# Loading the lags through GpSimd's queue, and half of the Toeplitz rows and a quarter of x ahead of the weights

### Which function is being tuned?

```python
# u: (8, 256, 128) float32
q, k, v = (einsum("bld,ed->bel", u, W) + b for W, b in (Wq, bq), (Wk, bk), (Wv, bv))
k = irfft(rfft(ssm_k_kernel, 512) * rfft(k, 512))[..., :256] + ssm_k_D[:, None] * k
# 16 heads of 8 channels: all 8 x 8 products of k and v in each head
kv = kq * vv
y = irfft(rfft(kv, 512) * rfft(ssm_kernel, 512))[..., :256] + kv * D[:, None]
y = (q5 * y).sum(axis=1)                       # back to (8, 128, 256)
x = layernorm(u + y.T @ Wo.T + bo)
h = silu(x @ w1.T * s1) * (x @ w2.T * s2)      # 128 -> 512, ternary weights times a scale
h = gelu(h @ h1.T * t1); h = gelu(h @ h2.T * t2)   # 512 -> 512
out = layernorm(x + h @ w3.T * s3)             # 512 -> 128
```

### What does the change do?

GpSimd's queue issues the loads of `dcol` and `lags` and, once GpSimd itself has made the sum, the store to `lags_out`; ScalarE's queue did all three, the store after its third `xrev`. SyncE waits for the stored lags ahead of the weights, not behind them: it issues the first two parts of `toep`, x of chunk 0, the four parts of the weights, the other two parts of `toep`, and x of chunks 1 to 3.

```diff
--- before.py
+++ after.py
@@ -342,19 +342,28 @@
                 sp.dma_start(t[:], a[name]).then_inc(loaded["small"], 16)
             for t, name in ((bo, "bo"), (s3_row, "s3_row")):
                 sp.dma_start(t[:], a[name].partition_broadcast(P)).then_inc(loaded["small"], 16)
+            def inputs(c):
+
+                full(sp, ("fwd", c, 0))
+                full(sp, ("fwd", c, 1))
+                sp.dma_start(tiles(c), a["x"][c]).then_inc(loaded[f"x{c}"], 16)
+
+            def toeplitz(i):
+
+                rows = bass.AP(tensor=lags_out, offset=QH * i * (P - 1 + L), ap=[[1, P], [P - 1 + L, QH], [1, L]])
+                sp.dma_start(toep[:, QH * i:QH * (i + 1)], rows).then_inc(loaded[f"toep{i}"], 16)
+
+            sp.wait_ge(lags_stored, 16)
+            toeplitz(0)
+            toeplitz(1)
+            inputs(0)
             for i in range(SEGS):
                 sp.dma_start(w[:, i * SEG:(i + 1) * SEG], a["w"][:, i * SEG:(i + 1) * SEG])\
                     .then_inc(loaded[f"w{i}"], 16)
-
-            sp.wait_ge(lags_stored, 16)
-            for i in range(4):
-                rows = bass.AP(tensor=lags_out, offset=QH * i * (P - 1 + L), ap=[[1, P], [P - 1 + L, QH], [1, L]])
-                sp.dma_start(toep[:, QH * i:QH * (i + 1)], rows).then_inc(loaded[f"toep{i}"], 16)
-            for c in range(CHUNKS):
-
-                full(sp, ("fwd", c, 0))
-                full(sp, ("fwd", c, 1))
-                sp.dma_start(tiles(c), a["x"][c]).then_inc(loaded[f"x{c}"], 16)
+            toeplitz(2)
+            toeplitz(3)
+            for c in range(1, CHUNKS):
+                inputs(c)
             for u in [s[1] for s in dve_steps if s[0] == "nrm1"]:
                 c, lo, hi = UNITS[u]
                 sp.wait_ge(norm1_ready, norm1_tiles(u))
@@ -365,6 +374,8 @@
         @block.gpsimd
         def _(pool):
             g = nc.gpsimd
+            g.dma_start(dcol[:], a["dd"]).then_inc(loaded["lags"], 16)
+            g.dma_start(lags[:, P - 1:], a["lags"]).then_inc(loaded["lags"], 16)
             g.memset(ident[:], 0.0).then_inc(const_ready, 1)
             g.memset(ones[:], 1.0).then_inc(const_ready, 1)
             g.memset(halves[:], -0.5).then_inc(const_ready, 1)
@@ -375,6 +386,8 @@
 
             pool.wait_ge(loaded["lags"], 32)
             g.tensor_tensor(lags[:, P - 1:P], lags[:, P - 1:P], dcol[:], ALU.add).then_inc(lags_ready, 1)
+            pool.wait_ge(lags_ready, 1)
+            g.dma_start(lags_out.ap(), lags[:]).then_inc(lags_stored, 16)
 
             def inverse_root(which, n, lo, hi, c, sems):
                 mv_ready, mv_count, veps_ready, rstd_ready = sems
@@ -438,8 +451,6 @@
         def _(act):
             act.dma_start(wqkv[:], a["wqkv"]).then_inc(loaded["wqkv"], 16)
             act.dma_start(bqkv[:], a["bqkv"].partition_broadcast(P)).then_inc(loaded["bqkv"], 16)
-            act.dma_start(lags[:, P - 1:], a["lags"]).then_inc(loaded["lags"], 16)
-            act.dma_start(dcol[:], a["dd"]).then_inc(loaded["lags"], 16)
             act.dma_start(kd[P - 32:, :], a["kd"]).then_inc(loaded["kd"], 16)
 
             for s in act_steps:
@@ -462,9 +473,6 @@
                     lo, hi = XT_PIECES[s[1]]
                     act.wait_ge(loaded[f"xT{s[1]}"], 16)
                     nc.scalar.activation(xTb[:, lo:hi, :], xT[:, lo:hi, ::-1], ACT.Copy).then_inc(back_ready, 1)
-                    if s[1] == 2:
-                        act.wait_ge(lags_ready, 1)
-                        act.dma_start(lags_out.ap(), lags[:]).then_inc(lags_stored, 16)
                 elif s[0] == "k2":
                     c = s[1]
                     src = full(act, ("inv", c, 1))
```

### Where does the old version spend its time?

One profiled execution on the slowest core, in us unless ns is written; L12 is line 12 of the kernel. 1 busy time (PEld: TensorE's weight loads), 2 busy tenths in 40 slices (PEclk: granted clock), 3 DMA queues, 4 the chain that ended last, 5 costly groups with the idle time before them and its releaser, 6 DMA issues.

```text
span 173.6 us, 2519 instructions
## 1 busy us (share of the span) xinstructions
PE 163.6 (94%) x790; PEld 132.5 (76%) x790; DVE 124.6 (72%) x258; ACT 99.3 (57%) x163; POOL 79.8 (46%) x88
## 2 busy tenths in 40 slices
PE   6899995999999999999999999999999999999970
PEld 3677573757888875888888888888888888899960
DVE  1349988999999997992636989673489976341651
ACT  2360699011105319655469985768999987773320
POOL 2007699989989994990200542204008620000222
PEclk9999999999999999999999999999999999999999
DMA  4999971002000000000000000010000100000021
GB/s 126 339 327 398 332 266 60 0 2 62 0 0 0 4 0 2 0 4 0 2 0 0 4 0 0 0 60 0 0 0 6 62 0 0 0 4 0 0 93 35
DMA packets 6159, 9.49 MB, mean 55 GB/s; under 512 B 833, under 2 KB 4225, under 8 KB 6145
## 3 DMA queue, kind: packets, MB, share of 16 engines
q1 hardware_dynamic: 5712, 8.86, 14.9%
q10 hardware_dynamic: 432, 0.45, 0.8%
HBM read 8.23 MB, written 1.07 MB: 54 GB/s over the span
## 4 chain that ended last, share of the span: by engine, by line
PE 74%; DMA 7%; DVE 5%; POOL 4%; issue 3%; ACT 2%; ACTq 1%; POOLq 0%; DVEq 0%
PE psum L841 44%; PE psum L801 12%; PE psum L800 6%; POOL xs_b L405 3%; DMA tok<-in_x 3%; DMA kd<-in_kd 3%; PE psum L788 3%; DVE prod_a L597 2%; PE psum L877 2%; PE psum L775 2%; PE psum L817 2%; DVE xs_a L597 1%; DVE tok L624 1%; PE psum L809 1%; PE psum L885 1%
## 5 line engine op out<-in xcount | busy, mean ns | idle before, releaser
L841 PE MATMUL psum<-hidden,wr 128*128 128x512 f32 (+1 forms) x312 | 67.7, 372 | 0.0
L841 PEld LDWEIGHTS psum<-hidden,wr 128*128 128x128 f32 x312 | 54.2, 188 | 9.7
L656 DVE TENSOR_TENSOR hidden<-ring,hidden 128x512 fp32r<-128x512 f32 x36 | 27.0, 763 | 23.4 <-ACT hidden L543 23.4
L523 ACT ACTIVATE ring<-psum,scales 128x512 f32<-128x512 f32 x44 | 29.8, 687 | 18.8 <-PE psum L841 18.4
L543 ACT ACTIVATE hidden<-ring 128x512 fp32r<-128x512 f32 x44 | 26.7, 630 | 2.7 <-DVE ring L650 2.2
L417 POOL TENSOR_TENSOR kv<-tok,k 128x512 f32<-128x512 f32 x16 | 16.7, 1066 | 18.9 <-PE psum L801 16.5
L616 DVE TENSOR_REDUCE y<-qy 128x64 f32<-128x512 f32 x32 | 20.7, 670 | 0.1
L607 DVE TENSOR_TENSOR qy<-psum,tok 128x512 f32<-128x512 f32 x32 | 20.7, 674 | 0.0
L423 POOL TENSOR_TENSOR hidden<-ring,hidden 128x512 fp32r<-128x512 f32 x8 | 11.8, 1483 | 18.7 <-ACT hidden L543 18.7
L383 POOL TENSOR_SCALAR rstd<-mv 128x4 f32<-128x4 f32 (+1 forms) x9 | 2.5, 273 | 36.6 <-DVE mv L689 29.9
L801 PE MATMUL psum<-kv,toep 128*128 128x256 f32 x64 | 19.0, 379 | 0.0
(11 more groups left out here) (92 smaller groups left out, 238.0 us busy)
## 6 DMA issues: line engine op xcount, KB each, us to landing
w<-in_w SPq DMA_DIRECT2D x4, 704.0 KB, 8.5
toep<-lags_out SPq DMA_DIRECT2D x4, 512.0 KB, 7.6
tok<-in_x SPq DMA_DIRECT2D x4, 256.0 KB, 4.3
xT<-in_xT SPq DMA_DIRECT2D x3, 256.0 KB, 6.1
out_x<-tok SPq DMA_DIRECT2D x3, 256.0 KB, 2.0
spec<-in_spec SPq DMA_DIRECT2D x1, 385.0 KB, 5.1
xT<-in_xT SPq DMA_DIRECT2D x2, 128.0 KB, 3.7
out_x<-tok SPq DMA_DIRECT2D x2, 128.0 KB, 2.4
```

The costliest lines, as they stand in the source:

```text
L523: nc.scalar.activation(ring_of(b), src, func, scale=scale).then_inc(act_ready, 1)
L656: v.tensor_tensor(t[:, 1, b[2], :], ring_of(b), t[:, 0, b[2], :].bitcast(F32), ALU.subtract)\
L841: ins = nc.tensor.matmul(out, wt, xt, start=(i == 0), stop=(i == len(todo) - 1))
```

### What were the times without the change?

| | before |
|---|---|
| time, median of 3 runs | 175.44 us (175.13 to 177.31) |
| profiled execution | 175.34 us, span 173.6 us |
| busy: PE, DVE, ACT, POOL | 94%, 72%, 57%, 46% of the span |
| bytes moved by DMA | 9.49 MB |
| chain that ended last | PE 74%, DMA 7%, DVE 5%, POOL 4% |

### What did the forecast say?

TensorE was taken to bound the kernel almost everywhere, with a chain of waits through x's transfer where the change acts. Sum: 175.4 + 2.2 - 0.4 of slack = 177.2 us, 80% range 175.0 to 179.8.

### Did it help?

New time over old: 1.0118, so slower.

| | before | after |
|---|---|---|
| time, median of 10 runs each | 176.08 us (175.13 to 178.53) | 178.27 us (177.43 to 179.34) |
| ratio after / before | | 1.0118, 95% interval [1.0074, 1.0163] |
| profiled execution | 175.34 us, span 173.6 us | 179.89 us, span 178.1 us |
| mean granted clock in it | 0.999 | 0.979 |

The kernel became about 1.2% slower. The ratio leaves disturbed runs out; a median over all runs does not.

The account below looks back on a forecast made before the run.

Parts of the forecast that it names:

- Toeplitz rows sooner give nothing, as TensorE never waited for them: At TensorE's Toeplitz products: it never waits for Toeplitz rows, so fetching half of them sooner gives nothing by itself.
- The store lands at 10.5 to 12 us and the queue is empty for 1 to 3 us: Lags' store on GpSimd's queue: lands at 10.5 to 12 us; SyncE's wait for it leaves 1 to 3 us of empty queue.
- x lands at 27.5 to 29.5 us and TensorE waits longer: Second quarter of x: lands at 27.5 to 29.5 us instead of 26.4; VectorE starts late, TensorE idles before its Toeplitz products.
- The fourth weight segment lands at 24 to 26 us, so ScalarE's sums of the weights may hold TensorE a little: At L823: fourth weight segment around 24 to 26 us; ScalarE's weight sums may hold TensorE a little, overlapping x's delay.
- The engines are at a share of 1 from 4 to 24 us; kept always busy they would land this x no sooner: DMA queue ahead of x's second quarter: full from 4 to 24 us, every byte kept, so x lands no sooner.
- an earlier kd gives nothing: kd leaves ScalarE's queue about 0.95 us sooner, where L575 waited 1.2 us, but this ends in the same x wait.
- 0.4 us of slack are given back later: Later in the kernel, after the delayed x: slack gives back 0.4 us of the loss.
- 2.2 us for the later x: Term added to the time for the second quarter of x landing later: 2.2 us.

### Why was the prediction right?

The main cause, outright: the changed order makes SyncE wait for the stored lags before any weight is issued, and in that time the DMA queue runs dry (31 GB/s from 9 to 12 us, 296 before). What stands ahead of the second quarter of x is moved later by that much, this x lands at 29.12 us instead of 26.44, and VectorE, whose list has the step for it in front, keeps TensorE waiting for 3.8 us instead of 1.7. The gap put alone into the kernel before made it 2.4% slower (180.24 us, with 36 GB/s from 9 to 12 us); the changed kernel with SyncE's old order and so without the gap, GpSimd's queue kept, took 175.22 us, a ratio of 0.998 [0.995, 1.001] to before; and the changed kernel with the late transfer kept but VectorE's steps on x moved behind the products took 175.84 us, a ratio of 1.000 [0.995, 1.004].

- "Toeplitz rows sooner give nothing, as TensorE never waited for them": held. With half of them in front, TensorE has no wait that they end, before or after.
- "The store lands at 10.5 to 12 us and the queue is empty for 1 to 3 us": held. The store was issued at 7.40 us, took 3.2 us and landed at 10.6 us. The missing bytes give the delay: (296 - 31) GB/s over 3 us is 0.80 MB, and (423 - 299) GB/s over the next 2 us is 0.25 MB, together 1.05 MB; at the 377 GB/s of 14 to 24 us that is 2.8 us, beside a measured 2.7 us. Load is what sets the store's duration: with two weight segments issued ahead of the wait, the same store took 6.9 us. By the Trainium skill, "DMA: Bandwidth & Descriptors", section "Anatomy of one DMA — SWDGE (gpsimd) path", a transfer from GpSimd's queue costs about 2 us fixed plus its bytes over 436 GB/s, which as an estimate gives 2.1 us for these 24 KB. The traces have 3.2 and 6.9 us, so the measurement decides.
- "x lands at 27.5 to 29.5 us and TensorE waits longer": held, 29.12 us. TensorE went on 1.81 us later (32.16 instead of 30.35), less than the 2.7 us of the landing, since VectorE needed 2.9 us from the landing to its second product where it had needed 3.8.
- "The fourth weight segment lands at 24 to 26 us, so ScalarE's sums of the weights may hold TensorE a little": held, and it cost nothing. The segment landed at about 24.4 us, and TensorE waited 0.3 us for the sums, but began this step at 26.25 us, where it had begun at 26.49.
- "The engines are at a share of 1 from 4 to 24 us; kept always busy they would land this x no sooner, and an earlier kd gives nothing": wrong for the landing, not settled for the time. From 9 to 12 us the share before was 0.87. The changed kernel with SyncE's old order has no gap and still loads kd early; its share there was 0.94, x was issued 0.90 us sooner and landed 0.85 us sooner (25.59 us), and TensorE went on at 29.45 us. Whether the earlier issue or the fuller engines brought it sooner was not separated. In the time nothing of it can be told from noise (a ratio of 0.998 [0.995, 1.001]).
- "0.4 us of slack are given back later": wrong. GpSimd's first step of the later chain through xs_b, before and after:

```profile
56.34 1.27 POOL xs_b L405
60.65 1.27 POOL xs_b L418
```

  It came 4.3 us late, and the span ended 4.5 us late. With four useless matmuls that keep the clock up, TensorE was 1.9 us late at 32.26 us and the span ended 2.2 us late. Nothing was given back in either.
- The sum had no term for TensorE's clock. In the profiled execution it fell to 0.50 during the idle 3.8 us; four useless matmuls in that time kept it at 1.00 and took 2.3 us off the span, and 0.84 us off the median (178.27 to 177.43; 0.4 us by the ratios to before). The Trainium skill, "TensorE: Matmul & The Clock Gate", section "What's actually happening", has the clock gated by how busy TensorE has been recently. The trace agrees in that the clock fell in the idle stretch and came back after work resumed; with two weight segments ahead of the wait, though, TensorE idled for 3.7 us at the same place and the clock stayed at 1.00.

The direction and the path were forecast, and the size came out near in part by luck. The forecast rise was 1.8 us: 2.2 us for the later x, less 0.4 us of slack. The measured ratio puts 2.1 us on the 175.44 us known at the time, 177.5 us (the median of ten runs is 178.27 us, beside 176.08 us before). The 2.2 us were a little too large: TensorE went on 1.8 us later, and with its clock kept up the changed kernel was 0.96%, or 1.7 us, slower than before. The 0.4 us of slack do not exist, and these two errors offset each other. The clock, some 0.4 to 0.8 us, was left out, and that is the side on which the forecast fell short.

### What carries over to other kernels?

A wait in the program of the engine that issues the loads stops every transfer behind it, needed or not: put it behind enough independent bytes to outlast what is waited for, and remember that those bytes slow the awaited transfer itself (3.2 us became 6.9). Before moving a load forward, find in the waits whether anyone waits for it, and which load at the queue's end someone does wait for. A late transfer can cost through the order in which an engine works off its list: moving VectorE's two steps on x behind the work that TensorE needs brought the changed kernel back to the time of before, without touching a transfer.

### What did the runs show of the hardware?

- The same 24 KB store, issued at 7.3 to 8.2 us, took 2.8 us (ScalarE's queue, in the kernel before with only the gap) or 2.5 to 3.2 us (GpSimd's queue, three runs) with nothing behind it, but 6.5 us (ScalarE's) and 6.5 and 6.9 us (GpSimd's) with weights being moved. The load counted, the issuing queue hardly.
- TensorE's clock did not answer to an idle stretch in the same way each time. In the changed kernel TensorE was idle from 28.4 to 32.2 us; the clock halved at about 30.7 us, while it was still idle, and stayed so until about 37.5 us. In the profiled run with two weight segments ahead of the wait, TensorE also waited 3.7 us and the clock stayed at 1.00 from 30 to 36 us (that execution took 177.31 us, the others of the same kernel 178.90 to 180.78 us). Why it differs is open.
